# The next group's first rows sent ahead of the quarter load, and the output projection in three split passes

### What does this kernel compute?

```python
def reference(x, wq, bq, ..., Wg, Wu, Wd, Wr, temperature):     # x: 4 x 2048 x 256, float32
    x = x + attention(layernorm(x))     # 16 heads of 16, causal, softmax(q k^T / 4) v, then @ wo + bo
    x = x + experts(layernorm(x))       # 8 experts of 256, all computed, mixed with routing weights
    return x
# experts: w = routing weights from sigmoid(x @ Wr / temperature), a zone and a top-2 fallback
#          out = sum over e of w[e] * ((silu(x @ Wg[e]) * (x @ Wu[e])) @ Wd[e])
```

### Which lines change?

In `group` of the attention's SyncE program, `store_maxima(n + 1, 1 - k, 3)` moves in front of `next_quarter(n, k, 1)`. In the feed phase, `wo` is split once on VectorE into a high and a low fp32r part, and GpSimd splits each tile's divided numerators the same way; the output projection runs three fp32r passes (high by high, high by low, low by high; `PASSES`) in place of one float32 matmul.

```diff
@@ attend, sync: group
                 if not very_first:
                     store_reciprocals(n - 1)
+                if after:
+                    store_maxima(n + 1, 1 - k, 3)
                 if load:
                     next_quarter(n, k, 1)
-                if after:
-                    store_maxima(n + 1, 1 - k, 3)
                 store_output(n, 1)
@@ feed
+        wo_s = [sb(f"wo{n}", [P, KT, D], F32R) for n in range(2)]
+        att_s = [sb(f"att{n}", [P, KT, TILE], F32R) for n in range(2)]
...
@@ feed, gpsimd: divided
                 for c in range(KT):
-                    pool.tensor_tensor(num[:, c], num[:, c], rec[:, c], ALU.mult).then_inc(att_ready, 1)
+                    pool.tensor_tensor(num[:, c], num[:, c], rec[:, c], ALU.mult).then_inc(att_step, 1)
+                for c in range(KT):
+                    wait_apart(pool, att_step, t * (2 * KT) + c + 1, passed_pool)
+                    pool.tensor_copy(att_s[0][:, c], num[:, c]).then_inc(att_step, 1)
+                for c in range(KT):
+                    pool.wait_ge(att_step, t * (2 * KT) + KT + c + 1)
+                    pool.tensor_tensor(att_s[1][:, c], num[:, c], att_s[0][:, c].bitcast(F32),
+                                       ALU.subtract).then_inc(att_ready, 1)
@@ feed, vector
             dve.reciprocal(temp_r[:], temp[:]).then_inc(w_ready, 1)
+            dve.tensor_copy(wo_s[0][:], wo_sb[:]).then_inc(wo_step, 1)
+            dve.wait_ge(wo_step, 1)
+            dve.tensor_tensor(wo_s[1][:], wo_sb[:], wo_s[0][:].bitcast(F32), ALU.subtract).then_inc(wo_step, 1)
@@ feed, tensor: project_out
                         for c in range(KT):
-                            ins = pe.matmul(ps_x[m][:, j * D:(j + 1) * D], num[:, c, first:first + P], wo_sb[:, c],
-                                            start=c == 0, stop=c == KT - 1)
+                            for n, (wh, ah) in enumerate(PASSES):
+                                ins = pe.matmul(ps_x[m][:, j * D:(j + 1) * D], att_s[ah][:, c, first:first + P],
+                                                wo_s[wh][:, c],
+                                                start=c == 0 and n == 0,
+                                                stop=c == KT - 1 and n == len(PASSES) - 1)
...
             pe.wait_ge(consts, 16 * 4)
+            pe.wait_ge(wo_step, 2)
             project_out(0)
```

More of the change, by code:

```diff
@@ L1057, in feed @@
         att_ready = sem("att_ready")
+        att_step, wo_step = sem("att_step"), sem("wo_step")
         xb_ready = sem("xb_ready")
@@ L1380, in project_out @@
                         for c in range(KT):
-                            ins = pe.matmul(ps_x[m][:, j * D:(j + 1) * D], num[:, c, first:first + P], wo_sb[:, c],
-                                            start=c == 0, stop=c == KT - 1)
+                            for n, (wh, ah) in enumerate(PASSES):
+                                ins = pe.matmul(ps_x[m][:, j * D:(j + 1) * D], att_s[ah][:, c, first:first + P],
+                                                wo_s[wh][:, c], start=c == 0 and n == 0,
+                                                stop=c == KT - 1 and n == len(PASSES) - 1)
                     ins.then_inc(y_psum, 1)
```

### What did one profiled run look like?

How to read it: one execution, slowest core, us unless ns; L and a number is a source line. 1 busy time by engine, 2 the same in 40 slices (tenths; PEclk the granted TensorE clock), 3 DMA queues, 4 the chain that set the end, 5 groups by cost and what they waited for, 6 DMA issues and landing times. The chain is left out here.

```text
span 3345.8 us, 61280 instructions
## 1 busy us (share of the span) xinstructions
PE 3040.3 (91%) x19520; PEld 1974.7 (59%) x19520; DVE 2471.4 (74%) x4286; ACT 1498.0 (45%) x1975; POOL 528.4 (16%) x684
## 2 busy tenths in 40 slices
PE   6756998998999989989989999599999999999999
PEld 5643444444444444444444443488888888888888
DVE  6857776777787778677877784577777777777776
ACT  2221565665666566566666667222222322222221
POOL 5650011101110111011101111511121111111110
PEclk9975797888898899688998999799999999999999
DMA  5873011111111121112011201201100011001000
GB/s 181 292 248 95 24 49 49 34 44 51 53 35 45 50 53 36 38 49 60 25 50 48 60 8 42 89 26 32 40 26 27 26 31 29 26 28 42 28 7 13
DMA packets 186190, 183.15 MB, mean 55 GB/s; under 512 B 32176, under 2 KB 131888, under 8 KB 185904
## 3 DMA queue, kind: packets, MB, share of 16 engines
q1 hardware_dynamic: 185904, 179.29, 18.3%
HBM read 109.98 MB, written 69.21 MB: 54 GB/s over the span
## 5 line engine op out<-in xcount | busy, mean ns | idle before, releaser
L840 DVE TENSOR_REDUCE at_part<-at_psm 128x1 f32<-128x512 f32 (+5 forms) x1584 | 1355.6, 887 | 426.2 <-PE at_psm L901 343.3
L773 ACT ACTIVATE at_probs<-at_pss 128x1024 f32<-128x1024 f32 (+3 forms) x1280 | 1081.2, 894 | 653.2 <-PE at_pss L885 648.5
L901 PE MATMUL at_psm<-at_k,at_q 48*128 48x512 f32 (+2 forms) x3584 | 854.3, 394 | 149.2 <-DVE at_part L840 96.0
L901 PEld LDWEIGHTS at_psm<-at_k,at_q 48*128 48x128 f32 x3584 | 487.2, 204 | 781.8 <-DVE at_part L840 578.5
L885 PE MATMUL at_pss<-at_q,at_k 50*128 50x512 f32 (+3 forms) x2560 | 649.8, 433 | 31.7 <-DMA at_q<-m_all 27.0
L970 PE MATMUL at_pso<-at_probs,at_v 128*32 128x512 f32 (+3 forms) x5120 | 672.4, 601 | 0.3 <-POOL at_probs L731 0.2
L1188 ACT ACTIVATE fe_silu<-fe_psg 128x512 f32<-128x512 f32 x256 | 153.0, 598 | 894.9 <-PE fe_psu L1411 894.5
L1411 PE MATMUL fe_psg<-fe_x2s,fe_w_ex 128*128 128x512 f32 x1536 | 405.1, 398 | 20.7 <-DVE fe_h_f L1298 11.1
L1411 PE MATMUL fe_psu<-fe_x2s,fe_w_ex 128*128 128x512 f32 x1536 | 402.3, 396 | 0.0
L885 PEld LDWEIGHTS at_pss<-at_q,at_k 50*128 50x128 f32 x2560 | 341.8, 207 | 94.8 <-ACT at_probs L773 37.0
L1423 PE MATMUL fe_psd<-fe_w_ex,fe_h 128*128 128x256 f32 x3072 | 393.3, 284 | 0.7 <-DVE fe_x L1312 0.7
(11 more groups left out here) (117 smaller groups left out, 1706.0 us busy)
## 6 DMA issues: line engine op xcount, KB each, us to landing
v_all<-pr_v SPq DMA_DIRECT2D x64, 256.0 KB, 4.2
at_q<-q_hi SPq DMA_DIRECT2D x256, 64.0 KB, 2.3
at_k<-k_hi SPq DMA_DIRECT2D x256, 64.0 KB, 2.3
at_v<-v_all SPq DMA_DIRECT2D x64, 256.0 KB, 3.7
pr_x<-in_L_attn_x_dram SPq DMA_DIRECT2D x16, 512.0 KB, 4.4
q_hi<-pr_qk_h SPq DMA_DIRECT2D x16, 512.0 KB, 2.8
q_lo<-pr_qk_l SPq DMA_DIRECT2D x16, 512.0 KB, 3.7
k_hi<-pr_qk_h SPq DMA_DIRECT2D x16, 512.0 KB, 4.6
```

What stands on the lines that cost most here:

```text
L773: act.activation(probs[u % RING][:, 2 * half:2 * half + 2, first:], ps_s[half][:, :, first:], ACT.Exp, scale=HD ** -0.5).then_inc(exp_read ...
L840: dve.tensor_reduce(out, values, AX_X, ALU.max).then_inc(reduced, 1)
L901: ins = pe.matmul(ps_m[:, bank, first:first + many * P], q_st[k][stack, h // 2, query:query + P], k_st[k][stack, h // 2, key:key + many * ...
```

### How fast was the old version?

| what | value |
|---|---|
| measured time, median of 3 | 3336.9 us (3324.29 to 3363.77) |
| the profiled execution: time, span | 3347.51 us, 3345.8 us |
| PE, DVE, ACT, POOL busy over the span | 91%, 74%, 45%, 16% |
| stretch 300 to 2095 us (attention): PE busy, DVE busy, mean granted clock | 1645.65 us, 1336.14 us, 0.88 |
| stretch 2175 to 3340 us (feed, but for its start): the same | 1154.67 us, 867.04 us, 1.00 |
| PE at_pss waiting for DMA at_q<-m_all | 27.0 us, 11 times, longest 2.9 us |
| granted clock from 1008 to 1020 us; from 1990 to 2054 us | 0.50; 1.00 |
| GpSimd at the feed's start: cast 128x512 to fp32r; subtract 128x512 to fp32r | 0.61 us; 1.26 us |
| PE waiting for POOL be_num at the first output projection | 9.85 us |
| SyncE in the group of rows 1 below: issue of next_quarter(n, k, 1) begins | 991.55 us |

### What did the forecast say?

Attention was taken as bound by TensorE and VectorE together, the feed phase as full on TensorE. Group changes giving 7 x 10 + 7 x 4, about 98 us, and net nothing from the feed phase led to 3238 us, range 3190 to 3290.

### Did it help?

Faster: a run takes 3.1% less time than it did.

| | before | after |
|---|---|---|
| measured time, median | 3330.6 us (3316.28 to 3363.77) | 3232.59 us (3217.34 to 3242.76) |
| ratio | | 0.9688, 95% interval 0.9604 to 0.9773 |
| profiled span | 3345.8 us | 3235.2 us |
| end of the attention phase (last times-v matmul) | 2096.94 us | 1980.61 us |
| from there to the end (feed phase) | 1248.86 us | 1254.59 us |

The kernel became 3.1% faster. In the two profiled executions the attention phase ends 116.3 us earlier, and the feed phase is 5.7 us longer. Some executions of a program fall into a slower state; a time is the median of all executions and a ratio compares the means of those outside that state, so the two can differ by some tenths of a per cent.

What follows compares the result with a forecast made beforehand.

Steps and rivals of the forecast that it cites:

- The rows leave some 10 us sooner, ahead of need, and are sent before the loads behind them could start anyway: Attention's SyncE queue: next group's row maxima go before the quarter loads, about 10 us sooner, still finishing before 991.55.
- A boundary without a return of PE's loop gives back about 10 us, and there are seven: Attention phase, group changes where PE's loop does not return: a late boundary costs about 10 us; 7 x 10 expected back.
- At seven boundaries the loop returns, the clock falls there anyway, and 4 us come back: Attention phase, seven group changes with PE's loop returning: its own 2.5 to 2.9 us idle follows; about 4 us back each.
- the step that the clock falls there anyway: At seven group changes, PE's loop return idles 2.5 to 2.9 us some 8 us later, expected to lower the clock regardless.
- The sum of 98 us for the attention phase: Attention phase total over 14 boundaries: 7 x 10 + 7 x 4, about 98 us.
- In the feed phase, 8 us back and 7.5 us lost, net nothing: Output projection: fp32r passes give back about 8 us; waits for GpSimd ahead of tiles 0 and 1 lose 7.5 us.

### Why was the prediction right, and which terms were off?

The main cause of the measured outcome is TensorE's clock. Before, at 11 changes of group, TensorE stood idle for at most 2.9 us, waiting for row maxima that had stood some 10 us in the SyncE queue, and then ran at half clock for 10 to 51 us; the change takes the idle away, and the mean granted clock of the attention phase goes from 0.89 to 0.97. Of the 116.3 us by which that phase became shorter, 27.0 were recorded idle; the other 89 are put down to the clock by subtraction. With the rows sent ahead of the quarter load and nothing else changed, the kernel took 3237.15 us against 3337.97, about what the whole change gives. With the idle filled by throwaway matmuls it took 3302.13 against 3337.97 though the rows came as late as ever. With the rows early and 40.1 us of other idle put in the same place it took 3356.09, against 3324.47 of the kernel before measured beside it, and the clock of the attention phase was 0.89 again.

The Trainium skill, in "TensorE: Matmul & The Clock Gate", section "HAM oscillation — how this bites in real kernels", says that waits for a transfer between groups of matmuls throw the engine back to its low clock, so that the next group starts cold each time. The traces agree: 0.50 in the 20 us behind such a wait of 2.02 us before, 1.00 at the same change of group after. In that section's example the waits last some 3 to 5 us; here waits of 1.85 to 2.89 us were enough.

Point by point:

- *The rows leave some 10 us sooner, ahead of need, and are sent before the loads behind them could start anyway.* Right in what counts: they left 0.51 us after the copy began, in place of 9.97 us, and TensorE's wait for them is gone. Off in a detail: the quarter load began 5.95 us after the copy (1059.59 to 1065.54) where it had been 3.29 us (988.26 to 991.55), so it was held up by 2.7 us. And the loads ahead of the rows were twelve, not nine: nine is the number of lines that the timeline gives them, some of which hold two. The sum does not use that count. No wait of TensorE for that load appeared.
- *A boundary without a return of PE's loop gives back about 10 us, and there are seven.* The size was right, the count was not: 8 of the 14 periods, from one copy of the next group's first rows by ScalarE to the next, have no return. They took 890.91 us in all before and 804.11 after, 10.9 us less each on average (5.7 to 22.8). The mechanism does not cover all of them: three of the eight began without a recorded wait for the rows, with the clock already at 0.50 some 6 us ahead of the change of group, and still gave back 9 us each. What lowered the clock there stays open.
- *At seven boundaries the loop returns, the clock falls there anyway, and 4 us come back.* The loop returned at six; those periods took 679.59 us before and 650.22 after, 4.9 us less each. The idle of the return is still there (3.1 to 3.5 us), and the clock did fall behind each, but for 3 to 7 us in five of the six and for long only once: that period took 120.62 us at a mean of 0.80, the next one of the kind 104.94 at 0.98. So the step that the clock falls there anyway, for long enough to leave only 4 us, failed in five of six: those five gave back 8.0 us each, while the sixth became 10.5 us longer. That the average lies near the 4 forecast is luck. The sum of 98 us for the attention phase was 18 us short of the 116.3 of the two traces; with eight and six in place of seven and seven it would have been 104. That the medians differ by 98.0 us is partly luck: single executions of the kernel before lie 47 us apart.
- *In the feed phase, 8 us back and 7.5 us lost, net nothing.* With the projection changed alone, the ratio was 1.0024 (0.9984 to 1.0065) and the feed phase took 1248.8 us in the trace where it had taken 1248.86, so "net nothing" holds. In the trace of the whole change the terms are: the wait before the first projection grew from 9.85 to 14.15 us and that before the second from 3.11 to 7.14; from the end of the attention to the start of the second projection 82.78 us passed in place of 75.55, 7.2 us lost, as forecast; the second projection itself ran at half clock, 1.8 us lost, which the sum did not have. Each later projection takes 3.03 us in the timeline in place of 3.62, 0.59 us shorter, which for 14 tiles is 8.3 us, but from behind the second projection to the end only 3.3 us were gained (1169.97 to 1166.67). The other 5 us went to the clock: behind three idles of 1.8 us at returns of PE's loop over the tiles it fell for some 3.4 us (0.83 in the 10 us around each, one of them in the line below), and the time from one projection to the next was 76.9 to 77.0 us there in place of some 75.1 at the other three returns. The kernel before had idles of up to 1.79 us at those returns and 1.00 throughout.

```profile
2420.00:2430.00 10.00, 8.16 (x33) 6.65 (x33) 8.33 (x26) 1.20 (x2) 0.00 (x0) 0.83 0.16 55
```

### What carries over to other kernels?

When a busy TensorE stands still for two or three microseconds at a regular place, read the granted clock in the 20 us behind it before pricing the stall: here the low clock cost two to three times what the idle itself did (89 us to 27.0 by the change, 92.5 to 40.1 with the idle put back). In a queue that issues in order, put the transfer that the next matmul needs ahead of loads that nothing needs for a while, above all where those loads have a wait of their own. A saving of 0.6 us per tile on TensorE is easily spent at the one place where the operations that pay for it cannot hide.

### What did the runs show of the hardware that was not expected?

The length of an idle did not tell how long the clock would stay low. In the kernel after, five of the six idles of over 3 us where PE's loop returns were followed by only 3 to 7 us at half clock; in the kernel before, one of 2.02 us at a change of group was followed by a stretch at half clock that reached to some 1143 us, over 30 us. The lines are from the timeline after and the timeline before:

```profile
1180.45 0.50 PE L901 MATMUL at_psm<-at_k,at_q 48*128 48x512 f32 x2 [3.54 <-issue]
```
```profile
1112.98 1.22 PE L885 MATMUL at_pss<-at_q,at_k 50*128 50x512 f32 x4 [2.02 <-DMA at_q<-m_all]
```

In the 20 us that begin at the first, the mean clock was 0.91 (window of the kernel after, 126 matmuls):

```profile
1180.00:1200.00 20.00, 18.08 (x126) 8.54 (x128) 14.46 (x17) 12.01 (x13) 0.57 (x3) 0.91 0.31 84
955.00:998.00 43.00, 39.62 (x173) 17.95 (x173) 22.09 (x27) 18.01 (x21) 0.57 (x3) 0.52 0.16 46
```

The second row is the one return that cost much, in the same kernel.

The clock also fell without a long idle. In the kernel before, at three changes of group, it was low some 6 us before the first scores, which then waited for nothing; the longest recorded idle just ahead was 0.51 us, for VectorE. One of the three, in the timeline and in a window of 20 us:

```profile
665.60 0.71 PE L901 MATMUL at_psm<-at_k,at_q 48*128 48x512 f32 x2 [0.51 <-DVE at_part L840]
...
671.38 1.64 PE L885 MATMUL at_pss<-at_q,at_k 50*128 50x512 f32 x4
```
```profile
664.00:684.00 20.00, 19.19 (x103) 8.72 (x103) 13.23 (x17) 11.65 (x16) 2.54 (x4) 0.57 0.30 74
```

Also, a busy engine did not get its clock back at once: in the stretch behind that one return TensorE was busy 39.62 of 43 us at a mean of 0.52, and in the kernel before with the idle filled by throwaway matmuls 54.80 of 56 us at 0.54. What makes one idle cheap and the next dear was not tried.
